# Splitting all layer 2 B stacks once, in a wide layout, by way of DRAM

### What is the reference?

```python
# layer 2; its input x is what layers 0 and 1 left
def lora_add(base, inp, A, B):
    Ab = A[layer_idx][lora_indices]
    Bb = B[layer_idx][lora_indices]
    t = jnp.einsum('bri,bni->bnr', Ab, inp)
    return base + jnp.einsum('bor,bnr->bno', Bb, t) * SCALE
gate = lora_add(jnp.einsum('bnh,fh->bnf', x, W_gate), x, A_gate, B_gate)
up = lora_add(jnp.einsum('bnh,fh->bnf', x, W_up), x, A_up, B_up)
act = jax.nn.silu(gate) * up
down = lora_add(jnp.einsum('bnf,hf->bnh', act, W_down), act, A_down, B_down)
# the chain of layers
x = x + _L0_cond_ref(...)
x = x + _L1_cond_ref(...)
x = x + _L2_cond_ref(...)
x = x + _L3_cond_ref(...)
```

### What does the change do?

The gathered `b2_tiles` (11 x 32 x 1024 floats) are loaded once as one flat block of 128 rows by 2816 columns into `b2_lo`. ScalarE writes the high part into `b2_hi` in two halves of 1408 columns, VectorE leaves the low part in place, and both are written to DRAM (`b2_parts`). Each tile's `gs` is then loaded ready from them into one of four slots: the first three quarters from the high part, the last from the low part. The passes over `gs` of each tile are gone. The load of the second weight tile is issued behind the wide load. `mask_tgu(0)` and its stacking stand earlier in VectorE's and ScalarE's order. The memory of `b2_hi` is that of `b12` and a part of `t12_raw`, that of `b2_lo` reaches into `tgu_stack`, so their first writers wait for the stores.

```diff
+B2_COLS = NF * PR * GS // P
-        gs = at("gs", 160, 2 * GS, F32R).rearrange("p (s n) -> p s n", s=2)
-        gs_raw = at("gs_raw", 168, 2 * GS, F32).rearrange("p (s n) -> p s n", s=2)
+        gs = at("gs", 160, 4 * GS, F32R).rearrange("p (s n) -> p s n", s=4)
+        b2_lo, b2_hi = at("b2_lo", 168, B2_COLS, F32), at("b2_hi", 96, B2_COLS, F32)
+        b2_parts = nc.dram_tensor("b2_parts", (2, NF, PR, GS), F32).ap()
+        def wide(tiles):
+            flat = tiles.rearrange("f r n -> (f r n)")
+            return flat.rearrange("(p n) -> p n", p=P)
...
             def load_gs(f):
-                if f < 2:
-                    sp.wait_ge(b2_gathered, BATCH * 16)
-                    sp.wait_ge(block_done, 2 * KD)
-                    sp.wait_ge(b0_lo, 1)
-                    sp.wait_ge(a1_placed, 1)
+                if f < 4:
+                    sp.wait_ge(b2_hi_put, 16)
+                    sp.wait_ge(b2_lo_put, 16)
                 else:
-                    sp.wait_ge(gs_lo, f - 1)
+                    sp.wait_ge(up1_part, f - 3)
                 for q in range(4):
-                    sp.dma_start(gs_raw[quad(q), f % 2, :], b2_dram[f, :, :]).then_inc(gs_in[f % 2], 16)
+                    sp.dma_start(gs[quad(q), f % 4, :].bitcast(F32), b2_parts[q // 3, f]).then_inc(gs_in[f % 4], 16)
...
             gather_b2()
+            sp.wait_ge(b2_gathered, BATCH * 16)
+            sp.wait_ge(block_done, 2 * KD)
+            sp.wait_ge(b0_lo, 1)
+            sp.wait_ge(a1_placed, 1)
+            sp.dma_start(b2_lo, wide(b2_dram)).then_inc(b2_in, 16)
             load_wgu(1)
+            sp.wait_ge(b2_hi_done, 2)
+            sp.dma_start(wide(b2_parts[0]), b2_hi).then_inc(b2_hi_put, 16)
+            sp.wait_ge(b2_lo_done, 2)
+            sp.dma_start(wide(b2_parts[1]), b2_lo).then_inc(b2_lo_put, 16)
             load_gs(0)
...
             def gate0_adapter(f):
-                pe.wait_ge(gs_lo, f + 1)
+                pe.wait_ge(gs_in[f % 4], 64 * (f // 4 + 1))
...
# ScalarE
             def stack_tgu(h):
                 if h == 0:
-                    sc.wait_ge(block_done, 2 * KD)
+                    sc.wait_ge(b2_lo_put, 16)
...
+                if name == "B12_0":
+                    sc.wait_ge(b2_hi_put, 16)
...
+            def split_b2(i):
+                sc.wait_ge(b2_in, 16)
+                c = slice(i * B2_COLS // 2, (i + 1) * B2_COLS // 2)
+                hi(b2_hi[:, c].bitcast(F32R), b2_lo[:, c]).then_inc(b2_hi_done, 1)
...
             split_w(0)
+            split_b2(0)
+            split_b2(1)
             split_x(2, [0, 1])
             split_w(1)
             split_x(2, [2, 3])
             stack_t(3)
-            split_gs(0)
-            split_gs(1)
...
             keep_s1(1)
+            stack_tgu(0)
             split_operand("T3_0")
             split_operand("T3_1")
-            stack_tgu(0)
...
# VectorE
+                if name == "T1_0":
+                    ve.wait_ge(b2_hi_put, 16)
...
+            def split_b2(i):
+                ve.wait_ge(b2_hi_done, i + 1)
+                c = slice(i * B2_COLS // 2, (i + 1) * B2_COLS // 2)
+                lo(b2_lo[:, c], b2_lo[:, c], b2_hi[:, c]).then_inc(b2_lo_done, 1)
...
             lo_x(1, 3)
+            split_b2(0)
             add_x(2, 0)
             add_x(2, 1)
+            split_b2(1)
             split_w(0)
...
             lo_t(3)
-            split_gs(0)
-            split_gs(1)
             add_x(3, 0)
...
             split_operand("B22_1")
+            mask_tgu(0)
             sum_x("T2_1")
+            sum_x("T4_0")
+            lo_tgu(0)
+            sum_x("T4_1")
             split_operand("T3_0")
             split_operand("T3_1")
-            mask_tgu(0)
-            sum_x("T4_0")
-            sum_x("T4_1")
-            lo_tgu(0)
...
             for f in range(2, NF):
                 if f + 1 == NF:
                     for m in range(2):
                         split_dn(m)
                         split_act(m)
-                else:
-                    split_gs(f + 1)
```

More of the change, by code:

```diff
@@ L190, in build @@
         wgu_in = [sem(f"wgu_in{s}") for s in range(2)]
-        gs_in = [sem(f"gs_in{s}") for s in range(2)]
+        gs_in = [sem(f"gs_in{s}") for s in range(4)]
+        b2_in, b2_hi_done, b2_lo_done, b2_hi_put, b2_lo_put = (
+            sem(n) for n in ("b2_in", "b2_hi_done", "b2_lo_done", "b2_hi_put", "b2_lo_put"))
         dn_in = [sem(f"dn_in{s}") for s in range(3)]
@@ L217, in build @@
             sem(n) for n in ("tgu_done", "tgu_masked", "tgu_hi", "tgu_lo"))
-        s13_ready, s2_ready, s_ready, w_hi, w_lo, gs_hi, gs_lo = (
-            sem(n) for n in ("s13_ready", "s2_ready", "s_ready", "w_hi", "w_lo", "gs_hi", "gs_lo"))
+        s13_ready, s2_ready, s_ready, w_hi, w_lo = (
+            sem(n) for n in ("s13_ready", "s2_ready", "s_ready", "w_hi", "w_lo"))
         p1_done, p5_done, p7_done, p6_done = (sem(n) for n in ("p1_done", "p5_done", "p7_done", "p6_done"))
@@ L587, in b_of @@
                     c = ((h * NP + p) * 2 + g) * P
-                    return gs[:, f % 2, c:c + P]
+                    return gs[:, f % 4, c:c + P]
                 return lora_out(bank_of(which, f), b_of, tgu_stack[:, h, g], True)
@@ L950, in split_act @@
                 elif m == 1:
-                    sc.wait_ge(gs_lo, NF - 1)
+                    sc.wait_ge(up1_part, NF - 1)
                 elif m == 2:
@@ L1017, in _ @@
             silu_0(1)
-            split_gs(2)
             silu_1(1)
@@ L1025, in _ @@
                 keep_s7(f)
-                if f + 1 < NF:
-                    split_gs(f + 1)
-                else:
+                if f + 1 == NF:
                     split_dn(0)
```

### Where does the old version spend its time?

The page is one execution under the profiler, slowest core; times in us unless marked ns, Lnnn a source line. Parts: engine busy times, 40 slices in busy tenths (PEclk is TensorE's granted clock), DMA queues, the critical chain, the costliest instruction groups (busy, mean ns, idle before and its releaser), DMA issues.

```text
span 284.5 us, 4213 instructions
## 1 busy us (share of the span) xinstructions
PE 274.7 (97%) x1333; PEld 226.5 (80%) x1333; DVE 210.1 (74%) x298; ACT 135.6 (48%) x201; POOL 147.8 (52%) x230
## 2 busy tenths in 40 slices
PE   7999999999979999999999999999999999999993
PEld 5676787888868778888888888888888888888881
DVE  2784989799996499969976886867649559655372
ACT  4753243543368736653654554525266345433232
POOL 0144897446320387699767443308699753444200
PEclk9999999999999999999999999999999999999999
DMA  6976823742700022663342433004962321324003
GB/s 172 380 203 192 195 89 106 215 137 67 205 6 0 0 76 82 163 165 89 88 149 96 136 90 116 3 0 108 253 172 97 96 91 37 111 56 168 0 0 147
DMA packets 18815, 32.41 MB, mean 114 GB/s; under 512 B 5354, under 2 KB 7018, under 8 KB 18410
## 3 DMA queue, kind: packets, MB, share of 16 engines
q1 hardware_dynamic: 17898, 30.65, 36.8%
q0 software_dynamic: 896, 1.51, 2.3%
HBM read 29.53 MB, written 4.85 MB: 121 GB/s over the span
## 4 chain that ended last, share of the span: by engine, by line
PE 65%; DVE 14%; ACT 4%; issue 2%; DVEq 0%
PE bank L424 18%; PE bank L425 18%; PE bank L426 18%; PE bank L436 5%; PE bank L443 4%; DVE xc L1076 2%; ACT tgu_stack L821 2%; DVE x_sum L1143 2%; DVE gs L1076 2%; DVE t_raw L1076 1%; DVE x_sum L1145 1%; DVE ws L1076 1%; DVE w_split L1076 1%; DVE t_own L1156 1%; DVE xb L1076 1%
## 5 line engine op out<-in xcount | busy, mean ns | idle before, releaser
L1512 POOL TENSOR_TENSOR s<-s,s 128x512 f32<-128x512 f32 x11 | 19.3, 1759 | 48.0 <-ACT s L925 48.0
L425 PE MATMUL bank<-actv,dns 128*128 128x512 f32 x88 | 34.5, 392 | 0.0
L424 PE MATMUL bank<-actv,dns 128*128 128x512 f32 x88 | 34.5, 392 | 0.0
L426 PE MATMUL bank<-actv,dns 128*128 128x512 f32 x88 | 34.3, 389 | 0.0
L1076 DVE TENSOR_TENSOR dns<-dn_raw,dns 128x512 fp32r<-128x512 f32 x22 | 15.9, 722 | 20.8 <-ACT dns L821 20.7
L1438 POOL TENSOR_TENSOR wraw<-wraw 128x256 f32<-128x256 f32 x33 | 29.0, 894 | 0.9
L821 ACT ACTIVATE dns<-dn_raw 128x512 fp32r<-128x512 f32 x22 | 13.8, 628 | 29.8 <-PE bank L426 22.2
L1076 DVE TENSOR_TENSOR ws<-wraw,ws 128x1792 fp32r<-128x1792 f32 x11 | 23.4, 2126 | 1.1 <-ACT ws L821 1.1
L1076 DVE TENSOR_TENSOR gs<-gs_raw,gs 32x1024 fp32r<-32x1024 f32 x11 | 22.3, 2033 | 0.5 <-ACT gs L821 0.3
L1486 POOL CAST adn<-adn_raw 128x64 fp32r<-128x64 f32 x22 | 8.8, 402 | 25.3 <-PE bank L436 25.3
L821 ACT ACTIVATE ws<-wraw 128x1792 fp32r<-128x1792 f32 x11 | 18.7, 1699 | 1.9 <-PE bank L443 1.9
(11 more groups left out here) (189 smaller groups left out, 758.2 us busy)
## 6 DMA issues: line engine op xcount, KB each, us to landing
wraw<-in_w SPq DMA_DIRECT2D x22, 256.0 KB, 3.1
gs_raw<-b_tiles SPq DMA_DIRECT2D x44, 128.0 KB, 2.8
dn_raw<-in_w SPq DMA_DIRECT2D x22, 256.0 KB, 2.7
x_sum<-in_xt SPq DMA_DIRECT2D x8, 256.0 KB, 6.6
out_t<-x_sum SPq DMA_DIRECT2D x8, 256.0 KB, 2.3
b_tiles<-in_l2b SPq DMA_DIRECT2D x8, 176.0 KB
w_raw<-in_w SPq DMA_DIRECT2D x4, 256.0 KB, 6.4
w_raw<-in_w SPq DMA_DIRECT2D x1, 1024.0 KB, 8.8
```

The source lines that it names most:

```text
L424: nc.tensor.matmul(psum, w_hi_, x_hi_, start=start, stop=False, skip_group_check=True)
L425: nc.tensor.matmul(psum, w_hi_, x_lo_, start=False, stop=False, skip_group_check=True)
L426: return nc.tensor.matmul(psum, w_lo_, x_hi_, start=False, stop=stop, skip_group_check=True)
L1512: nc.gpsimd.tensor_tensor(s5, s5, s7, ALU.add).then_inc(s57_done, 1)
```

### How fast was the old version?

| quantity | value |
|---|---|
| time, median of 3 runs (lowest, highest) | 285.22 us (284.69, 288.87) |
| profiled execution: time, span | 286.43 us, 284.5 us |
| TensorE busy | 274.7 us (97%) |
| VectorE busy | 210.1 us (74%) |
| ScalarE busy | 135.6 us (48%) |
| GpSimd busy | 147.8 us (52%) |
| TensorE busy in 110 to 260 us | 150.0 us, every window full |
| highest DMA rate in a fortieth of the span | 380 GB/s |
| `w_raw` load of 1024 KB, issue to landing | 8.8 us |
| `gs_raw` loads, 44 of 128 KB, issue to landing | median 2.8 us |

### What was expected?

TensorE was taken to bound the kernel, with only the passage from layer 1 to layer 2 able to move the end: 285.2 + 3.3 (new wait) - 1.5 (masked t) - 0.2 (small waits) = 286.8 us, range 284.0 to 289.5.

### Did it help?

The edit cost 1.1% of the run time.

The changed kernel takes 289.44 us (median of 20 runs, 287.75 to 290.86) against 285.9 us (20 runs, 284.69 to 288.87): ratio 1.0114, interval 1.0093 to 1.0135. By the ratio it is slower by some 3.3 us; 1.6 us had been forecast.

The account below looks back on a forecast made before the run.

Parts of the forecast that it names:

- The tile loop gives nothing back: Tile loop: smaller splits per tile come off VectorE and ScalarE, which already keep up with TensorE, and bring nothing.
- The wide load takes 6.5 us and lands at 56.7: Before layer 1's adds: the 1,408 KB load, issued no sooner than 50.2 us, is estimated at 6.5 us, landing at 56.7.
- The adds start 4.5 us late, t_stack's low part ends near 71.9, TensorE waits 3.3 us: Layer 1: adds start at 59.7 instead of 55.19; t_stack's last split ends near 71.9, TensorE wants it at 68.6.
- The 1.5 us wait for the masked t and small waits worth 0.2 go: Start of layer 2: earlier masking removes TensorE's 1.5 us wait for the first masked t; small waits save 0.2.
- Sum 286.8 us, 1.6 above before: Whole kernel: 285.2 + 3.3 new wait - 1.5 masked-t wait - 0.2 small waits = 286.8 us.
- The other side: Strongest counter-case, before t_stack: load lands by 53.5, some 2 us added within slack of 2.9, 1.5 won: 283.7 us.
- the trips through DRAM finish in time: Tile operands: the tiles' loads and trips through DRAM finish well before TensorE asks for them.

### Why was the prediction right in direction and too small?

**The main cause.** The changed kernel puts a 1,408 KB load, waited for by ScalarE and VectorE in their own order, and VectorE's wide split ahead of the work that TensorE needs next. VectorE starts the adds of layer 1 at 59.90 us instead of 55.19, the low part of t_stack begins 6.7 us late, and TensorE, with 2.9 us of slack there, waits 0.63 and 2.83 us. With the wide splits of both engines moved behind t_stack and the weight loads kept early, and all else of the change in place, TensorE's longest wait in the passage is 0.5 us and the kernel takes 285.74 us, ratio 0.999 (0.9963 to 1.0016), where the change has 1.0114.

**Step by step.**

- *The tile loop gives nothing back.* Right. From the same point of the loop to the end both kernels take 182.6 us, though VectorE is busy for 113.5 instead of 130.7 us there.
- *The wide load takes 6.5 us and lands at 56.7.* Right: issued at 50.15, landed at 56.42.
- *The adds start 4.5 us late, t_stack's low part ends near 71.9, TensorE waits 3.3 us.* Right: 4.7 us, 72.35 us, 3.46 us in two pieces. The small first piece, a bank that VectorE had not yet emptied, was not named.
- *The 1.5 us wait for the masked t and small waits worth 0.2 go.* Right in the trace of the change: from layer 2's products of xb with the adapters' A matrices to its first product with `tgu_stack` TensorE takes 9.60 us before and 7.38 after, which is 2.2 us won, 0.5 more than the listed waits. The earlier mask alone, in the kernel before, brought a ratio of only 0.9989 (0.9962 to 1.0017): there a wait at the next product with `tgu_stack`, that of the second half, took about half of the gain back.
- *Sum 286.8 us, 1.6 above before.* Too small: the ratio makes it 3.3 us. The two profiled executions, both at a clock of 1.00 in the passage, differ by 2.1 us: 4.0 lost ahead of the masked t (3.46 of listed waiting, and some 0.5 at the edges of the two waits, where matmuls that otherwise start 0.23 us apart don't overlap), 2.2 won at it, 0.3 lost behind it. The larger part of the error is a term that the sum left out, the clock behind a long wait. Of 20 runs of the changed kernel sixteen had a mean granted clock of 0.984 to 0.994 and a mean span of 287.9 us, the four others, at 1.00, 286.8. Where a trace caught it behind the same wait (with VectorE's adds of layer 1 put ahead of its wide split), the clock was 0.66 and then 0.50 in the two windows behind 2.94 us of waiting, and a stretch of 3.30 us took 4.62. Some tenths more come from the profiled execution of the kernel before, which was a little longer than the mean of its runs.
- *The other side: a load that lands by 53.5 us adds only some 2 us.* The load didn't land so early, so this was not tested. By the forecast's own lengths for the passes (1.3 and twice 1.7 us, less the 1.7 for which VectorE waits there anyway) it would add 3.0 us, and not fit into the slack of 2.9.

The Trainium skill, on its page "TensorE: Matmul & The Clock Gate" (section "What's actually happening"), says that a gate halves the array's clock depending on how busy it has been of late; the trace just named agrees with 0.50 behind the wait, and the profiled run of the change, at 1.00 behind a wait of 2.83 us, shows that not every execution pays.

**Two constraints stood close behind the first.** Moving VectorE's wide subtractions alone behind t_stack gave no gain (289.66 us, ratio 1.0125): ScalarE still waited 5.6 us for the load ahead of the high parts of x. Moving ScalarE's too, and the second weight tile's load ahead, left 2.86 us of waiting at another place, the product with the second half of `tgu_stack`, and the clock at 0.50 behind it, which cost some 2 us (287.26 us, ratio 1.0054): the stores and stack loads had pushed the next weight loads back, so that GpSimd summed at 83 to 91.5 us, beside VectorE's splits, which took 1.17 us each instead of 0.65. With those two loads ahead of the stores that wait went as well. The prediction had said that the trips through DRAM finish in time, which they do; it had not asked what queues behind them.

The Trainium skill, page "SBUF — State Buffer", section "SBUF: two separate sides", says that a VectorE instruction with two inputs in SBUF and a GpSimd instruction that reads SBUF exclude each other on a shared port pair for a whole instruction; the traces agree, with 1.17 against 0.65 us for the same subtraction with and without GpSimd beside it.

**What stays open.** That an earlier landing of the wide load cuts the waits in proportion is not shown: with the load taken from another input, and freed of the gather, the kernel took 287.78 us (ratio 1.0046), but in its profiled run, as fast as the median, the load landed no sooner and TensorE waited no less. Why it was faster is not known. The clock's share of the 3.3 us, about 1 us, was worked out from the runs' mean spans; in which place the clock fell in those runs is not recorded.

### What carries over to other kernels?

Work that is saved on an engine off the critical path is worth nothing, and the one-off work that pays for it has to be placed: look for the next thing that the bounding engine needs from that queue, and its slack (here 2.9 us against a shift of 6.7). An in-order engine that waits for a load holds up all that stands behind it, and a store or a waiting issue in a shared DMA queue does the same to the loads behind it; move all of them, for moving one only uncovers the next. Count a stall of about 3 us of TensorE at more than its length, since the clock may fall behind it, and look for the next wait before counting the whole of one that is removed.

### What did the runs show of the hardware?

- Behind a wait of 2.94 us of TensorE the granted clock was near 0.5 for some 3 us, at a cost of 1.3 us; behind one of 2.86 us, at another place, it was at 0.50 to 0.66 for some 7 us, at a cost of some 2 us, and behind one of 2.56 us there about as long. Behind waits of 2.83 and 2.81 us it stayed at 1.00. Over 20 runs the change's clock had a median of 0.994.
- A load of 128 rows of 11 KB took 6.3 us from issue to landing; one of the same size from another tensor, issued 1.6 us sooner, when the last gather had just been issued, took 7.9 us and landed at the same time. Whether the gather or the source made it longer was not tested.
- VectorE's subtraction of 128x512 took 0.65 us a piece alone and 1.17 beside GpSimd's sums; two of 128x1408 took 3.16 us alone and 5.32 us beside them.
